# Closing a blocked scan at the output: rows rebuilt in PSUM from chunk ends and weighed powers

**Profiler page.** The page is one execution under the profiler, slowest core; times in us unless marked ns, Lnnn a source line. Parts: engine busy times, 40 slices in busy tenths (PEclk is TensorE's granted clock), DMA queues, the critical chain, the costliest instruction groups (busy, mean ns, idle before and its releaser), DMA issues.

```text
span 108.5 us, 4019 instructions; the slowest of 8 cores (107.4 to 108.5 us)
## 1 busy us (share of the span) xinstructions
PE 101.0 (93%) x1629; PEld 82.3 (76%) x1629; DVE 70.9 (65%) x183; ACT 62.1 (57%) x129; POOL 43.7 (40%) x60
## 2 busy tenths in 40 slices
PE   6999999999999979999999999899988999999950
PEld 6998776788788868777887888486967789769740
DVE  0463944736779578775846758787656686989930
ACT  5062389578663735778486668937343482971410
POOL 8932095913040638312213057630413026486600
PEclk9999999999999999999999999999999999999995
DMA  2641401523520034000341144212110000000125
GB/s 70 162 118 14 143 0 49 146 61 78 144 68 9 2 84 132 6 6 0 93 125 38 22 105 127 60 45 64 51 48 0 9 3 0 0 3 0 45 109 142
DMA packets 11042, 6.45 MB, mean 59 GB/s; under 512 B 2372, under 2 KB 10791, under 8 KB 11024
## 3 DMA queue, kind: packets, MB, share of 16 engines
q1 hardware_dynamic: 10064, 5.71, 19.3%
q10 hardware_dynamic: 960, 0.49, 1.8%
HBM read 1.36 MB, written 0.79 MB: 20 GB/s over the span
## 4 chain that ended last, share of the span: by engine, by line
PE 77%; ACT 5%; SPq 4%; DVE 4%; issue 3%; DMA 2%; POOL 1%; ACTq 0%; DVEq 0%; POOLq 0%
PE v_ps L528 8%; PE op_ps L552 7%; PE qt_ps L515 7%; PE score_ps L505 7%; PE scan_ps L656 6%; PE job_ps L598 5%; PE pt_ps L539 5%; PE op_ps L576 5%; SPq L470 4%; PE pt_ps L711 4%; PE score_ps L656 4%; DMA v_sb<-v_tok 2%; PE qt_ps L562 2%; PE scan_ps L598 2%; PE qt_ps L656 2%
## 5 line engine op out<-in xcount | busy, mean ns | idle before, releaser
L1259 POOL TENSOR_TENSOR probs<-probs,mx 128x480 f32<-128x480 f32 (+1 forms) x17 | 16.0, 944 | 46.7 <-DVE mx L1027 46.7
L1014 DVE TENSOR_TENSOR probs<-score_ps,fixed_in 128x480 f32<-128x480 f32 (+1 forms) x17 | 10.6, 622 | 7.9 <-PE score_ps L505 7.9
L845 ACT ACTIVATE v_tok<-v_ps 120x512 f32<-120x512 f32 (+1 forms) x12 | 7.2, 599 | 9.6 <-PE v_ps L528 8.7
L528 PE MATMUL v_ps<-weights,xw 99*120 99x256 f32 (+1 forms) x48 | 12.6, 385 | 0.0
L836 ACT ACTIVATE q_sb<-qt_ps 128x256 f32<-128x256 f32 x16 | 6.2, 385 | 9.9 <-PE qt_ps L515 9.7
L515 PE MATMUL qt_ps<-xp,weights 99*128 99x128 f32 x64 | 11.0, 294 | 0.0
L1027 DVE TENSOR_REDUCE mx<-probs 128x8 f32<-128x480 f32 (+1 forms) x17 | 10.6, 622 | 0.5
L831 ACT ACTIVATE probs<-probs 128x480 f32<-128x480 f32 (+1 forms) x17 | 9.8, 577 | 1.8 <-POOL probs L1259 1.8
L505 PE MATMUL score_ps<-k_bd,q_sb 64*32 64x120 f32 x512 | 10.4, 270 | 0.1
L552 PE MATMUL op_ps<-v_sb,pt_sb 128*32 128x66 f32 x480 | 10.1, 223 | 0.2 <-DVE x L1047 0.2
L552 PEld LDWEIGHTS op_ps<-v_sb,pt_sb 128*32 128x32 f32 x480 | 7.7, 108 | 3.4 <-issue 3.3
(11 more groups left out here) (151 smaller groups left out, 203.1 us busy)
## 6 DMA issues: line engine op xcount, KB each, us to landing
v_sb<-v_tok SPq DMA_DIRECT2D x24, 123.8 KB, 2.7
v_sb<-v_tok SPq DMA_DIRECT2D x8, 82.5 KB
out<-by_token SPq DMA_DIRECT2D x3, 192.0 KB, 2.0
by_token<-in_x SPq DMA_DIRECT2D x1, 384.0 KB, 3.3
v_sb<-v_tok SPq DMA_DIRECT2D x8, 41.2 KB
weights<-in_weights SPq DMA_DIRECT2D x1, 198.0 KB
by_token<-in_x ACTq DMA_DIRECT2D x1, 192.0 KB, 3.1
by_token<-in_x SPq DMA_DIRECT2D x1, 192.0 KB, 3.5
```

The lines of the kernel that those rows point to most:

```text
L528: done = nc.tensor.matmul(dst, xw[:, g % 2, 2 * pair + t, 0:KC * (r1 - r0)], wv.rearrange("c (j e d) -> c e j d", e=2, d=depth), start=Tru ...
L1014: nc.vector.tensor_tensor(by_bank(probs[:, s % 2, heads_of(g), 0:NK], g), scores_of(g), by_bank(mask[:, heads_of(g)], g), ALU.add)\
L1259: nc.gpsimd.tensor_tensor(scores, scores, mx[:, s % 2, heads_of(g)].unsqueeze(2).broadcast_to(list(scores.shape)), ALU.subtract)\
```

**Starting point.**

| what | value |
|---|---|
| time, median of 3 | 110.17 us (110.1 to 110.25) |
| time of the profiled execution | 110.28 us |
| its span, slowest core | 108.5 us (cores 107.4 to 108.5) |
| busy in the span: PE / DVE / ACT / POOL | 101.0 / 70.9 / 62.1 / 43.7 us |
| PE in 100-102, 102-104, 104-106 us | 1.88 (35 matmuls), 2.00 (60), 0.50 (7) us |
| DVE in the same stretches | 1.92, 1.31, 0.56 us |
| ACT in the same stretches | 1.25, 0.00, 0.49 us |
| granted TensorE clock, 92 to 106 us | 1.00 in every stretch of 2 us |

**Computes.**

```python
x = x + attention_3x3(gn(x))          # 8 heads of 32, local 3x3 windows with offsets
z = gn(x)
# s6_scan along 32 columns, 32 rows, the diagonal and the anti-diagonal of each image:
h = h @ A + Bv * z_t                  # state of 96 channels, 32 steps
y_t = Cv * h + (Dv + res_scale) * z_t
out = x + y_columns + y_rows + y_diagonal + y_antidiagonal
```

**Modification.**

- The nine rest pieces go. The chunk ends of the columns and diagonals alone (34 sequences) are carried into the inner steps, in two groups (chunks 1 to 4, and 5 to 7) of three products and one addition each. The columns and the rows change places in `state`.
- The rows' inner steps are no longer finished in `state`. ScalarE weighs them as they stand inside the chunks; TensorE turns these onto the tiles, and adds the part from the chunk in front as a product of the copied chunk ends with `A^j diag(Cv)`, a weighed power that is made earlier (two TensorE products and two ScalarE copies). A tile now holds the tokens of one step of the chunks in half an image, so that a row product is 32 columns of weights at a time in 16 products a half, where it was 32.
- The columns of chunks 0 to 3 are weighed by ScalarE in one piece and turned straight onto the tiles, instead of being added to `own` by GpSimd. Lines of these chunks are added by VectorE, earlier.
- The factors for the lines (`line_gains`) move from VectorE to GpSimd.
- The last two stores of image 1 write four neighbouring tokens per partition (1,536 bytes); before, each run was one token (384 bytes). The order of the stores changes too.

```diff
@@ -61,9 +61,6 @@
     def end(c, back, *needs):
         piece(f"end{c}", back * length, slice(c, c + 1), ends, slice(c - back, c - back + 1), last, *needs)
-    def rest(c0, c1, power, *needs):
-        piece(f"rest{c0}.{power}", power, slice(c0, c1), slice(power - 1, power), slice(c0 - 1, c1 - 1), last, *needs)
     for j in range(1, length):
...
     end(3, 2, "pairs0")
     end(2, 1, "pairs0")
-    rest(1, 3, 1, "pairs0")
-    rest(1, 3, 2, "pairs0")
     end(5, 2, "end3", "pairs4")
     end(4, 1, "end3")
-    rest(1, 3, 3, "pairs0")
-    rest(3, 5, 1, "end2")
     end(6, 1, "end5")
     end(7, 2, "end5")
-    rest(3, 5, 2, "end2")
-    rest(3, 5, 3, "end2")
-    for power in range(1, length):
-        rest(5, 8, power, "end6")
     assert (chunks, groups) == (8, [(0, 2), (2, 5), (5, 8)])
     return pieces
-def pieces_through(pieces, chunk):
-    return max(n for n, p in enumerate(pieces) if p[1].start <= chunk < p[1].stop) + 1
+def pieces_over(pieces, c0, c1):
+    return max(n for n, p in enumerate(pieces) if p[1].start < c1 and c0 < p[1].stop) + 1
...
     y_v = out.rearrange("b h w c -> b (h w c)").rearrange("b (p n) -> b p n", p=P)
-    y_t = out.rearrange("b (t r) w c -> b (r w) t c", r=P // W)
+    y_t = out.rearrange("b h w c -> b (h w c)").rearrange("b (u p n) -> b u p n", u=2, p=P)
...
@@ -220,6 +209,10 @@
         b_bv = sb("b_bv", [C, 2, 1])
         s_dr = sb("s_dr", [C, 2, 1])
         state = sb("state", [C, 2, CHUNKS, CHUNK, NSEQ])
+        weighed_rows = sb("weighed_rows", [C, CHUNK - 1, H, CHUNKS])
+        ends_in_front = sb("ends_in_front", [C, H, CHUNKS])
+        ends_here = sb("ends_here", [C, H, CHUNKS])
+        weighed_powers = sb("weighed_powers", [C, CHUNK - 1, C])
...
         def columns(i, t0, t1):
-            return state[:, i].rearrange("c a j n -> c (a j) n")[:, t0:t1, 0:W]
+            return state[:, i].rearrange("c a j n -> c (a j) n")[:, t0:t1, H:H + W]
         def rows(i, t0, t1):
-            return state[:, i].rearrange("c a j n -> c (a j) n")[:, t0:t1, W:W + H]
+            return state[:, i].rearrange("c a j n -> c (a j) n")[:, t0:t1, 0:H]
...
+        DOWN_CHUNKS = [[(0, 4), (4, 8)]]
         LINE_CHUNKS = [(0, 4), (4, 8)]
         TILES = N_TOK // P
...
         PIECES = [scan_pieces(CHUNKS, CHUNK, [(0, 4), (4, 8)]), paired_pieces(CHUNKS, CHUNK, SCAN_GROUPS)]
+        RESTS = [(1, 5), (5, 8)]
+        REST_BANKS = [pt_ps, job_ps]
...
+        def rest_bank(n):
+            c0, c1 = RESTS[n]
+            return REST_BANKS[n][0:C, 0:(c1 - c0) * (CHUNK - 1) * (W + 2)].rearrange("c (a j n) -> c a j n", j=CHUNK - 1, n=W + 2)
+        def half_of_rows(ap, u):
+            return ap[:, HALF * u:HALF * u + HALF, :].rearrange("c h a -> c (h a)")
...
             n = TILES // 2
-            return y_t[1][:, n * u:n * u + n, :], by_token[:, 1, n * C * u:n * C * (u + 1)].rearrange("p (t c) -> p t c", c=C)
+            return y_t[1, u], by_token[:, 1, n * C * u:n * C * (u + 1)]
...
@@ -480,9 +487,9 @@
                 sp.dma_start(y_v[0][:, half], by_token[:, 0, half]).then_inc(stored, 16)
             store(0)
-            store(1)
             sp.wait_ge(tiles_copied[0], 1)
             sp.dma_start(*tiles_to_store(0)).then_inc(stored, 16)
+            store(1)
             sp.wait_ge(stored, 16 * 4)
...
             def out_transposes(u):
                 pe.wait_ge(y_ready, u + 1)
+                pe.wait_ge(rests_made, u + 1)
                 for j in range(NJ // 2):
                     done = nc.tensor.transpose(OUT_BANKS[0][u][:, C * j:C * j + C], y_cm[:, u * (NJ // 2) + j, :], ident[0:C, 0:C])
                 done.then_inc(out_done, 1)
...
             def tile(t):
-                return OUT_BANKS[1][2 * t // TILES][:, C * (t % (TILES // 2)):C * (t % (TILES // 2) + 1)]
+                return OUT_BANKS[1][t // CHUNK][:, C * (t % CHUNK):C * (t % CHUNK) + C]
...
+            def weigh_powers():
+                for n, power in enumerate((T1, T2)):
+                    done = nc.tensor.matmul(job_ps[0:C, C * n:C * n + C], powers[:, power, :], c_diag[:, :], start=True, stop=True)
+                done.then_inc(weighing_done, 1)
+            def weigh_last_power():
+                pe.wait_ge(weighing_made, 1)
+                nc.tensor.matmul(job_ps[0:C, 2 * C:3 * C], powers[:, T1, :], weighed_powers[:, 1, :], start=True, stop=True).then_inc(weighing_done, 1)
+            def rest_products(n):
+                c0, c1 = RESTS[n]
+                pe.wait_ge(scan_add[1], pieces_over(PIECES[1], c0 - 1, c1 - 1))
+                if n == 1:
+                    pe.wait_ge(weighing_made, 2)
+                for j in range(CHUNK - 1):
+                    done = nc.tensor.matmul(rest_bank(n)[:, :, j, :], powers[:, POWER[j + 1], :], state[:, 1, c0 - 1:c1 - 1, CHUNK - 1, H:NSEQ], start=True, stop=True)
+                done.then_inc(rests_done, 1)
             def out_own(u):
-                if u == 0:
-                    pe.wait_ge(lines_added[1], 2)
-                    pe.wait_ge(down_pool[1], len(DOWN_CHUNKS[1]))
-                else:
-                    pe.wait_ge(last_lines, 2)
-                for t in range(TILES // 2 * u, TILES // 2 * (u + 1)):
-                    done = nc.tensor.matmul(tile(t), own[:, 1, P * t:P * t + P], ident[0:C, 0:C], start=False, stop=t == TILES // 2 * (u + 1) - 1, is_transpose=True)
-                done.then_inc(tiles_done, 1)
+                pe.wait_ge(last_lines, 2 * (u + 1))
+                by_step = own[:, 1, HALF * W * u:HALF * W * (u + 1)].rearrange("c (q j) -> c j q", j=CHUNK)
+                for j in range(CHUNK):
+                    done = nc.tensor.matmul(tile(CHUNK * u + j), by_step[:, j], ident[0:C, 0:C], start=False, stop=u == 1 and j == CHUNK - 1, is_transpose=True)
+                if u == 1:
+                    done.then_inc(tiles_done[1], 1)
+            def out_columns():
+                pe.wait_ge(down_weighed[1], 1)
+                by_step = weighed[:, 0, 0:HALF * W].rearrange("c (q j) -> c j q", j=CHUNK)
+                for j in range(CHUNK):
+                    done = nc.tensor.matmul(tile(j), by_step[:, j], ident[0:C, 0:C], start=False, stop=j == CHUNK - 1, is_transpose=True)
+                done.then_inc(tiles_done[0], 1)
+            def out_inner_rows(u):
+                pe.wait_ge(rows_weighed, 1)
+                for j in range(CHUNK - 1):
+                    nc.tensor.matmul(tile(CHUNK * u + j), half_of_rows(weighed_rows[:, j], u), ident[0:C, 0:C], start=False, stop=False, is_transpose=True)
             def out_rows(u):
+                pe.wait_ge(edge_zeroed, 1)
+                pe.wait_ge(weighing_made, 2)
                 pe.wait_ge(scan_add[1], len(PIECES[1]))
-                for h in range(H // 2 * u, H // 2 * (u + 1)):
-                    part = slice(W * (h % CHUNK), W * (h % CHUNK) + W)
-                    nc.tensor.matmul(tile(h // CHUNK)[part], rows(1, 0, W)[:, :, h], c_diag[:, :], start=False, stop=False)
+                pe.wait_ge(ends_copied, 4)
+                for j in range(CHUNK):
+                    ends, weights_ = (ends_in_front, weighed_powers[:, j, :]) if j < CHUNK - 1 else (ends_here, c_diag[:, :])
+                    for q in range(4):
+                        nc.tensor.matmul(tile(CHUNK * u + j)[32 * q:32 * q + 32], half_of_rows(ends, u)[:, 32 * q:32 * q + 32], weights_, start=False, stop=False)
...
             group_statistics(op_ps, stats2[:, 1]).then_inc(g2_done, 1)
             scan_product(0, next(rest))
-            keep_busy(4, job_ps)
+            pe.wait_ge(dr_made, 1)
+            weigh_powers()
+            keep_busy(3, pt_ps)
             scan_product(0, next(rest))
-            keep_busy(1, job_ps)
-            pe.wait_ge(dr_made, 1)
-            for p in range(len(PIECES[1])):
+            weigh_last_power()
+            ends = next(p for p, piece in enumerate(PIECES[1]) if piece[1].step)
+            for p in range(ends + 4):
                 scan_product(1, p)
                 if p == 0:
                     pe.wait_ge(averaged2, 1)
                     open_tiles(0)
                     pe.wait_ge(scan_add[0], len(PIECES[0]))
                     open_tiles(1)
+            for p in range(ends + 4, ends + 6):
+                scan_product(1, p)
+            rest_products(0)
+            for p in range(ends + 6, len(PIECES[1])):
+                scan_product(1, p)
+            out_inner_rows(0)
+            out_inner_rows(1)
+            rest_products(1)
             out_transposes(0)
             out_rows(0)
-            out_transposes(1)
             out_rows(1)
             out_own(0)
+            out_columns()
+            out_transposes(1)
             out_own(1)
...
+            def weigh_powers(n0, n1):
+                act.wait_ge(weighing_done, n0 // 2 + 1)
+                nc.scalar.activation(weighed_powers[:, n0:n1, :].rearrange("c k n -> c (k n)"), job_ps[0:C, C * n0:C * n1], ACT.Copy).then_inc(weighing_made, 1)
+            def weigh_rows():
```

(74 more changed lines are left out.)

**Outcome.** Change in run time: -0.6%.

The changed kernel takes 109.58 us against 110.25 us before, both medians of 17 runs of this comparison: ratio 0.994, 95% interval 0.9926 to 0.9954, so faster by 0.6%, or 0.67 us. One of the changed kernel's runs was disturbed (121.12 us, with TensorE's clock at 0.83 on two cores) and is left out of the ratio.

A forecast was written before the change was run, and what follows sets the result against it. From 97.30 us TensorE's nearly gapless work, then ScalarE's copy and the store, were taken to set the end. 110.17 - 0.5 (TensorE) - 0.35 (last store) = 109.3 us, range 108.6 to 110.1.

The forecast's parts named there:

- laying the tiles on TensorE: TensorE from the joining of the chunk ends to ScalarE's last copy: 6.75 us instead of 7.24, 0.5 less.
- the last store: Store of 192 KB at the end, 3.0 us to land before: runs of four tokens give back 0.3 to 0.4 us.
- The row products: TensorE's products adding the rows' part to the tiles: 32 instead of 64 at the same pace, 0.85 us instead of 1.7.
- chunk ends with the first rest products: Start of TensorE's last stretch: six end pieces and the first three rest products, of 136 columns, 2.2 us.
- inner rows turned: TensorE's six turns of the rows' inner steps, at 0.12 us each: 0.7 us.
- second rest products: TensorE's second group of rest products, after the turns of inner rows: 0.6 us.
- image 0's first turns: TensorE's first turns of image 0, ahead of the row products: 0.5 us.
- own, columns, image 0's second turns and own again: TensorE's last four groups of turns before the copy, 0.48 us each: 1.9 us.
- the products for the weighed powers: Weighed powers made earlier: about 0.3 us more on ScalarE was forecast, and no time on TensorE.
- The row elements: ScalarE's weighing of 768 row elements: 1.2 to 1.8 us, hidden behind TensorE by only 0.5 to 1 us.
- own was complete: VectorE, with two sums of about 0.5 to 0.6 us for nine, finishes own near 102.6 us, before TensorE wants it.
- the rival in which ScalarE's scattered writes hold TensorE up: Writes cost twice the estimate, ends and columns come 1.5 us later, TensorE waits: 110.7 us; chance of slower 0.10.

**Why the prediction was right in direction and wrong in its terms.**

The forecast was 109.3 us: 0.5 us less for laying the tiles on TensorE and 0.35 less for the last store. A turn, below, is a transposition on TensorE; a half is half of image 1's tiles.

**Main cause.** The kernel became 0.67 us faster (109.58 against 110.25) because the last two stores write runs of 1,536 bytes instead of 384. With the short runs put back into the changed kernel it took 110.19 us, 1.0004 times the kernel before (0.9991 to 1.0018); with the long runs alone in the kernel before it took 109.39 us, 0.993 times (0.9906 to 0.9953), as much as the whole change (0.994, 0.9926 to 0.9954). From the last copy to the end of the span the eight cores took 3.75 us before, 3.14 after, 3.81 with the short runs back, 3.07 with the long runs alone. A packet of 384 bytes takes 22 ns in the traces and one of 1,536 bytes 65 ns, 26% less time a byte. The rest of the change comes out even: TensorE's work from the join to chunk 3's end to the last copy fell by 0.09 us (7.23 to 7.14), and 0.08 us came on ahead of it. The new laying is needed all the same. The long runs alone put the tokens in wrong places; it takes the new order of tokens in the tiles to make them right, and what this order costs TensorE is paid by what the rest saves, as told below. The Trainium skill, DMA: Bandwidth & Descriptors, "Why small descriptors are slow (HBM only)", gives a fixed overhead of about three cycles a packet beside one per 32 bytes; by that an estimate is 15 cycles for a run of 384 bytes and 51 for one of 1,536, 15% less time a byte. The traces agree with the direction and show somewhat more: 305 to 325 GB/s with short runs, 375 to 420 with long ones.

**The store: the direction held, the size was too small.** The forecast gave the long runs 0.3 to 0.4 us; they gave 0.61. I priced them from one landing time of 3.0 us, and allowed for three stores standing closer together. It fell to 2.1 us on the slowest core, and from 2.84 to 2.22 in the mean of the eight. Of these 0.62 us, 0.36 lie ahead of the end of the last store's last packet (2.14 to 1.78 us from the issue), and 0.26 between that packet and the notice of landing (0.70 to 0.44). What makes the second part shorter, no run isolates.

**The row products: the step that failed.** The row products add the rows' part to the tiles. The forecast halved them, from 1.7 to 0.85 us, because it took 32 products a half in the old code. There were 16, as now: the trace counts two records for each float32 product, and the old loop over 16 rows says so. They took 1.46 us. Nor would fewer have helped: with 4 products of 128 columns a half instead of 16 of 32 columns they took 1.78 us. The Trainium skill, TensorEngine Tiling (Array Packing), "Key Properties", says that tiles of the array work independently, on loads and products alike; these runs agree, since a record each of four narrow products takes 0.082 us together, and one record of a wide product 0.111.

**Why the old ones took 1.73 us and the new 1.46: changes of width.** The pace is the same. Eight sets of four records make 0.66 us, and that is what the second half takes in the new kernel, right behind the first. The other halves took 0.14 to 0.24 us more (0.90 and 0.83 before, 0.80 after). Each follows turns of 128 columns, the one of 0.90 after a wait for VectorE's last sum as well. The turns show the same from the other side. Four of them on neighbouring tokens take 0.33 or 0.34 us behind other turns, and 0.48 behind row products, in the kernel before as well as in the changed one with own and the columns in token order. With the row products at 128 columns, own's first turns took 0.46 us, where they took 0.65 behind narrow ones. So each change between 32 and 128 columns costs about 0.15 us here. Before there were four, now there are two, because both halves of the rows stand together. No run changed the order of the groups alone, so this is a reading of their times; every group fits it.

**The sum of TensorE's stretch: 6.75 us forecast, 7.14 measured, 7.23 before.** The other terms, forecast and measured: chunk ends with the first rest products 2.2 and 2.28; inner rows turned 0.7 and 0.50; second rest products 0.6 and 0.53; image 0's first turns 0.5 and 0.39; own, columns, image 0's second turns and own again 1.9 and 1.95. Only the row products missed by more than 0.2 us; had they been counted rightly, at their old 1.73 us, the sum would have been 7.6 us, the forecast for the laying a loss, and the time about 110.2 us. So that the laying was forecast to gain at all is owed to the miscount. The close last term is luck too. It priced each group of four turns at 0.48 us, which holds behind row products alone. The four groups took 0.65, 0.48, 0.33 and 0.49 us: a change of width in one and the stride, of which below, in three make up for the price. The turns of the rows' inner steps and image 0's first ones, priced at 0.12 us a turn, came out at 0.08 and 0.10.

**Where the saving in the scan went.** From the join to chunk 3's end on, the chain ends and rest products, with the waits for sums between and behind them, shrank from 4.18 us to 2.81 (2.28 + 0.53), 1.37 less, and the row products 0.27 less. That was paid back: 0.50 us for turning the rows' inner steps; 0.39 for image 0's first turns, which had been hidden while TensorE waited for the last sums; and own with the columns grew from 0.82 to 1.62 us, of which one group of four turns is new. Image 0's second turns took 0.15 less, as they no longer stand behind row products. Together 0.10 us less remain on this core.

**A hidden term: the stride.** The long runs need every fourth token in a tile, so own and the columns are loaded with a step of four elements. With the same turns on neighbouring tokens, four loads took 0.36 us instead of 0.56 and the stretch from the join to chunk 3's end to the last copy 6.66 us instead of 7.14. So the new layout costs TensorE 0.48 us, and gives the stores 0.61. Without the stride the new laying would have saved 0.57 us of the old 7.23: the work that the change takes off TensorE is real, and the stride takes nearly all of it back. The forecast took its price from turns of neighbouring tokens, and did not ask for the stride. The Trainium skill, SBUF — State Buffer, in the note on "cachelines" in "Door 1: The DMA port swizzle", says that reads within a 16-byte line come at full speed and that each step to a new line costs; four elements of float32 are one such line, and the trace agrees for these loads: four take 0.56 us against 0.36, and one record 217 ns against 140, as they overlap. Not every step costs time: the old row products read `state` at a step of 66 elements, their loads of 32 columns took 138 ns each, where loads of neighbouring elements take 110 after, and the pace of the products was the same, a set of four every 0.082 us.

**The work ahead of the scan.** The forecast let the products for the weighed powers pass free on TensorE. With three fillers (blank products) they take 1.06 us ahead of image 0's last piece, where four fillers took 0.95, and image 1's second scan product came 0.08 us later (3.47 against 3.39 us from the aggregation of the moments). With one filler instead of three behind them the stretch fell to 3.16 us, at a clock still at 1.00. So this queue sets the start of the scan.

**ScalarE and VectorE: right.** The row elements took 1.67 us, forecast 1.2 to 1.8. The last chunk ends were copied 0.6 us before the row products began, and own was complete at 103.19 us, over 1 us before its last turns at 104.37, so both stayed hidden as forecast, and the rival in which ScalarE's scattered writes hold TensorE up did not come. The predicted 109.3 us lay 0.3 below the measured 109.58: a laying 0.4 us too cheap and 0.08 us ahead of it that was left out, against a gain of the store forecast 0.26 us too small; and the kernel before, 110.17 us in the forecast, took 110.25 in this comparison. The time came close because these misses offset one another.

**What to carry to other kernels.**

At the end of a kernel, look first at how long the contiguous runs of the last stores are: with nothing behind them, their transfer is paid in full, and an address pattern can be worth more than a rewritten tail. Before pricing a group by its count in the profile, divide by the records that one instruction leaves, and check against the loop; and see what stands in front of the group, since the same four turns took 0.33 us behind their like and 0.48 behind narrow products. And when a layout makes a store contiguous, price the stride that it hands to the engine in front of it.

**What the runs showed of the hardware.**

- The last store, 192 KB from 128 partitions, landed 2.22 us after its issue in runs of 1,536 bytes and 2.84 us in runs of 384 (means of eight cores). A packet of 384 bytes took 22 ns, one of 1,536 bytes 65 ns.
- Four float32 weight loads of 128 columns in a row took 0.36 us on neighbouring elements and 0.56 on every fourth; a single record of them 140 and 217 ns. Four turns with them took 0.33 and 0.48 us.
- Between products of 32 columns and turns of 128, in either direction, the chain shows about 0.15 us beyond the pace of the group (0.83 against 0.66 us, 0.48 against 0.33).
- Sixteen float32 products of 32 columns on four parts of the array took 0.66 us behind their like and 0.80 behind turns of 128 columns, four of 128 columns 0.89 us, for the same sums.
- ScalarE weighed 768 elements with scattered writes in 1.67 us and 512 in 1.17; 512 in order took 0.71.
